# The recurrent cell's tanh as a sigmoid of twice the value, with other filler products and full rows

### Which function is being tuned?

```python
x = x + fp4_ffn(modulated(x, cond))          # layer 0: block-quantised products, no recurrence
x_proj = einsum('bli,ig->blg', x, Wk)        # layer 1
def step(carry, xp_t):
    c, h = carry
    f, o, g = split(xp_t + h @ Wr, 3)
    sf = sigmoid(f)
    c_new = c * sf + (1.0 - sf) * tanh(g)
    h_new = sigmoid(o) * tanh(c_new)
    return (c_new, h_new), h_new
x = x + routed_expert_mlp(hs)                # relu(relu(hs @ w1 + b1) @ w2 + b2) of the chosen expert
```

### What was edited?

The new state is kept as `(sigmoid(2c) - 0.5) * sigmoid(o)`, half of the former value, in half precision, and the scales of weights, projections and gates follow. The scan for the low part runs over 7 elements instead of 5, and that part is multiplied by a third copy of the weights, scaled down. The copy of the state to the history is two activations instead of one. In two products the rows that were left out are filled with zeros, so that they use all 128 rows: the last tile of the down projection (64 before) and the experts' bias (32 before). Filler products go from steps 33 to 39 of chunks 1 to 15 and one of two from step 49, where the other now stands behind the transposes; chunk 1 gets one more in each of steps 2 to 9 and 11.

```diff
-PARTS = ((HIGH, HIGH), (HIGH, LOW), (LOW, HIGH))
+R_PARTS = ((HIGH, HIGH), (HIGH, LOW), (LOW, DOWN))
...
-                rows = rows_of(f)
-                mm = pe.matmul(mm_b[:, :D], hq_t[:rows, f], wdown_t[:rows, f], ...)
+                mm = pe.matmul(mm_b[:, :D], hq_t[:, f], wdown_t[:, f], ...)
...
-        b2_s = sb("b2_s", [E, D])
+        b2_s = sb("b2_s", [P, D])
...
-        oh_t = sb("oh_t", [E, P])
+        oh_t = sb("oh_t", [P, P])
...
-                gf(HIGH, LOW, 0, 0)
-                g_of(HIGH, LOW, 1, 0)
+                gf(DOWN, LOW, 0, 0)
+                g_of(DOWN, LOW, 1, 0)
...
-                    idle(mm_b, 2 if s in (10, 12) else 1)
-                elif c and 33 <= s < 40:
-                    if s == 33 and m >= 1:
-                        pe.wait_ge(y_cut, m)
-                    idle(turn_b, 1)
-                elif c and n < CH and s in (49, 50):
-                    if s == 49:
-                        pe.wait_ge(x1_ready, n + 1)
-                    idle(mm_b, 2 if s == 49 else 1)
+                    idle(mm_b, 2 if s in (10, 12) or c == 1 else 1)
...
                     layer_one(n, s)
+                    if c and s in (49, 50):
+                        idle(mm_b, 1)
...
-                    act.activation(pace[:, m, :, 0], cells[:, m * B:(m + 1) * B, NODE - 1], ACT.Tanh).then_inc(tc_ready, 1)
+                    act.activation(pace[:, m, :, 0], cells[:, m * B:(m + 1) * B, NODE - 1], ACT.Sigmoid,
+                                   scale=2.0).then_inc(tc_ready, 1)
...
-                act.activation(hist[:, c % 2, :, :, s::STEPS]..., state[:, st % 2, :, :, :, 1]..., ACT.Copy)
+                act.activation(hist[:, c % 2, HIGH, :, s::STEPS], state[:, st % 2, HIGH, :, :, PLACE[HIGH]], ACT.Copy, scale=LIFT)
+                act.wait_ge(lo_ready, KD * (st + 1))
+                act.activation(hist[:, c % 2, LOW, :, s::STEPS], state[:, st % 2, LOW, :, :, PLACE[LOW]], ACT.Copy)
...
+            act.wait_ge(wr_high, 1)
+            act.activation(wr_h[:, DOWN], wr_h[:, HIGH], ACT.Copy, scale=1.0 / LIFT).then_inc(wr_down, 1)
...
-                v.scalar_tensor_tensor(state[:, at, HIGH, k, :, 1], pace[:, k, :, 1], H_SCALE, pace[:, k, :, 0], ALU.mult,
+                v.scalar_tensor_tensor(state[:, at, HIGH, k, :, PLACE[HIGH]], pace[:, k, :, 0], 0.5, pace[:, k, :, 1], ALU.subtract,
                                        ALU.mult).then_inc(hi_ready, 1)
...
-                    return t.rearrange("p b i -> p (b i)")[:, :B * TRIO - 1]
+                    return t.rearrange("p b i -> p (b i)")[:, :B * QUAD - 1]
```

More of the change, by code:

```diff
@@ L20 @@
 GATE_SCALE = W_SCALE * H_SCALE
+R_SCALE = 256.0
+R_GATE = R_SCALE / 2
+LIFT = 2 * H_SCALE
 FAR = 1e30
-HIGH, LOW = 0, 1
+HIGH, LOW, DOWN = 0, 1, 2
 PARTS = ((HIGH, HIGH), (HIGH, LOW), (LOW, HIGH))
+R_PARTS = ((HIGH, HIGH), (HIGH, LOW), (LOW, DOWN))
 NODE = 5
-TRIO = 3
+QUAD = 4
+PLACE = (1, 2)
 def build(nc, x, xt, condt, w_mod, w_gu, w_down, wk, wr, router, router_b, w1, b1, w2, b2, out):
@@ L75, in build @@
         wr_s = sb("wr_s", [P, KD, G3])
-        wr_h = sb("wr_h", [P, 2, KD, G3], F16)
+        wr_h = sb("wr_h", [P, 3, KD, G3], F16)
         w1_s = sb("w1_s", [P, KD * HID])
@@ L124, in build @@
         xp_o = sb("xp_o", [P, STEPS, W])
-        pace = sb("pace", [P, KD, B, TRIO])
-        state = sb("state", [P, 2, 2, KD, B, TRIO], F16)
+        pace = sb("pace", [P, KD, B, QUAD])
+        state = sb("state", [P, 2, 2, KD, B, QUAD], F16)
+        start = sb("start", [P, KD, B])
         fold = sb("fold", [P, W, NODE, 2])
@@ L149, in build @@
         in_x, in_xt = sem("in_x"), sem("in_xt")
-        consts, cleared, zeroed, ys_ready = sem("consts"), sem("cleared"), sem("zeroed"), sem("ys_ready")
+        consts, cleared, padded, zeroed, ys_ready = sem("consts"), sem("cleared"), sem("padded"), sem("zeroed"), sem("ys_ready")
         squared, var_done, var_ready, root_ready = sem("squared"), sem("var_done"), sem("var_ready"), sem("root_ready")
-        wr_high, wr_split = sem("wr_high"), sem("wr_split")
+        wr_high, wr_split, wr_down = sem("wr_high"), sem("wr_split"), sem("wr_down")
         w_high, w_split, scaled = sem("w_high"), sem("w_split"), sem("scaled")
@@ L232, in _ @@
             sp.dma_start(b1_s[:], b1).then_inc(in_small, 16)
-            sp.dma_start(b2_s[:], b2).then_inc(in_small, 16)
+            sp.wait_ge(padded, 1)
+            sp.dma_start(b2_s[:E], b2).then_inc(in_small, 16)
             sp.dma_start(w1_s[:], w1.rearrange("p k h -> p (k h)")).then_inc(in_w1, 16)
@@ L328, in down @@
                     pe.wait_ge(hq_kept, 2 * n + 2)
-                rows = rows_of(f)
-                mm = pe.matmul(mm_b[:, :D], hq_t[:rows, f], wdown_t[:rows, f], start=(f == 0), stop=(f == KF - 1))
+                mm = pe.matmul(mm_b[:, :D], hq_t[:, f], wdown_t[:, f], start=(f == 0), stop=(f == KF - 1))
                 if f == KF - 1:
@@ L355, in product @@
                     return pe.matmul(sums[:, :, :B], wr_h[:, w, k, g * D + m * P:g * D + (m + 1) * P],
-                                     state[:, s % 2, part, k, :, 1].unsqueeze(1).to_broadcast([P, REP, B]),
+                                     state[:, s % 2, part, k, :, PLACE[part]].unsqueeze(1).to_broadcast([P, REP, B]),
                                      start=False, stop=True, skip_group_check=True)
@@ L378, in recurrent @@
                 pe.wait_ge(lo_ready, KD * st + 1)
-                gf(HIGH, LOW, 0, 0)
-                g_of(HIGH, LOW, 1, 0)
+                gf(DOWN, LOW, 0, 0)
+                g_of(DOWN, LOW, 1, 0)
                 pe.wait_ge(lo_ready, KD * st + 2)
-                gf(HIGH, LOW, 0, 1).then_inc(gf_done, 1)
-                f_of(HIGH, LOW, 1, 0)
+                gf(DOWN, LOW, 0, 1).then_inc(gf_done, 1)
+                f_of(DOWN, LOW, 1, 0)
                 gf(HIGH, HIGH, 1, 1)
                 gf(LOW, HIGH, 1, 1)
-                gf(HIGH, LOW, 1, 1).then_inc(gf_done, 1)
+                gf(DOWN, LOW, 1, 1).then_inc(gf_done, 1)
                 if st == 0:
@@ L395, in recurrent @@
                 for m in range(KD):
-                    for a, w in PARTS:
+                    for a, w in R_PARTS:
                         for k in range(KD):
@@ L580, in _ @@
             pe.wait_ge(wr_split, 1)
+            pe.wait_ge(wr_down, 1)
             idle(turn_b, 20)
@@ L663, in keep_xp @@
                                        xp_banks[g][:, m * P:(m + 1) * P].rearrange("p (b t) -> p b t", b=B).unsqueeze(1)
-                                       .to_broadcast([P, 2, B, STEPS]), ACT.Copy, scale=2 * GATE_SCALE)
+                                       .to_broadcast([P, 2, B, STEPS]), ACT.Copy, scale=2 * R_GATE)
                 else:
@@ L668, in keep_xp @@
                     a = act.activation(dst, xp_banks[g].rearrange("p (m b t) -> p m b t", m=KD, b=B), ACT.Copy,
-                                       scale=GATE_SCALE)
+                                       scale=R_GATE)
                 if m != 0:
@@ L679, in gate_functions @@
                                    gates[:, m, col:col + 3 * B].rearrange("p (q b) -> p b q", b=B), ACT.Sigmoid,
-                                   scale=1.0 / GATE_SCALE).then_inc(gf_ready, 1)
+                                   scale=1.0 / R_GATE).then_inc(gf_ready, 1)
                 for m in range(KD):
@@ L683, in gate_functions @@
                     act.activation(pace[:, m, :, 1], gates[:, 2 + m, col:col + B], ACT.Sigmoid,
-                                   scale=1.0 / GATE_SCALE)
+                                   scale=1.0 / R_GATE)
                     act.wait_ge(c_ready, KD * st + m + 1)
-                    act.activation(pace[:, m, :, 0], cells[:, m * B:(m + 1) * B, NODE - 1], ACT.Tanh).then_inc(tc_ready, 1)
+                    act.activation(pace[:, m, :, 0], cells[:, m * B:(m + 1) * B, NODE - 1], ACT.Sigmoid,
+                                   scale=2.0).then_inc(tc_ready, 1)
             def keep_onehot(m):
@@ L690, in keep_onehot @@
                 act.activation(oh_tb[:E], turn_a[:E, :P], ACT.Copy)
-                act.activation(oh_t[:], turn_a[:E, :P], ACT.Copy).then_inc(oht_ready, 1)
+                act.activation(oh_t[:E], turn_a[:E, :P], ACT.Copy).then_inc(oht_ready, 1)
             def hidden(m, q, part, bk=None):
@@ L712, in keep_state @@
             def keep_state(st):
+                c, s = divmod(st - 1, STEPS)
+                act.wait_ge(hi_ready, KD * (st + 1))
+                act.activation(hist[:, c % 2, HIGH, :, s::STEPS], state[:, st % 2, HIGH, :, :, PLACE[HIGH]], ACT.Copy, scale=LIFT)
                 act.wait_ge(lo_ready, KD * (st + 1))
-                c, s = divmod(st - 1, STEPS)
-                act.activation(hist[:, c % 2, :, :, s::STEPS].rearrange("p a k b -> p (a k) b"),
-                               state[:, st % 2, :, :, :, 1].rearrange("p a k b -> p (a k) b"), ACT.Copy).then_inc(hist_kept, 1)
```

(28 more changed lines are left out.)

### Where does the old version spend its time?

One profiled execution on the slowest core, in us unless ns is written; L12 is line 12 of the kernel. 1 busy time (PEld: TensorE's weight loads), 2 busy tenths in 40 slices (PEclk: granted clock), 3 DMA queues, 4 the chain that ended last, 5 costly groups with the idle time before them and its releaser, 6 DMA issues.

```text
span 1688.9 us, 100732 instructions
## 1 busy us (share of the span) xinstructions
PE 1615.6 (96%) x41341; PEld 1350.9 (80%) x41341; DVE 1328.6 (79%) x8590; ACT 1149.6 (68%) x7851; POOL 11.5 (1%) x12
## 2 busy tenths in 40 slices
PE   2699999999999999999999999999999999999998
PEld 1477788888878888888888888888888888888786
DVE  8688887878878787887878788787878878787674
ACT  1267776776767677676767767676776767667674
POOL 2000000000000000000000000000000000000000
PEclk7799899999999999999999999999999999999998
DMA  5000000000000000000000000000000000000000
GB/s 206 7 4 10 4 4 10 4 13 4 14 4 4 14 4 13 4 13 4 4 13 4 13 4 14 4 4 13 4 14 4 13 4 4 10 7 4 7 4 8
DMA packets 9581, 21.01 MB, mean 12 GB/s; under 512 B 1536, under 2 KB 7712, under 8 KB 8864
## 3 DMA queue, kind: packets, MB, share of 16 engines
q1 hardware_dynamic: 9120, 14.58, 2.5%
HBM read 12.48 MB, written 2.10 MB: 9 GB/s over the span
## 4 chain that ended last, share of the span: by engine, by line
PE 88%; DVE 5%; ACT 5%; issue 1%; DMA 0%; SPq 0%; DVEq 0%
PE gates L355 57%; PE mm_b L497 4%; PE mm_a L311 3%; PE mm_b L330 3%; PE turn_b L436 3%; PE turn_b L497 3%; ACT fold L678 3%; PE mm_b L426 3%; PE mm_a L426 3%; PE mm_a L344 2%; PE mm_b L311 2%; DVE state L919 1%; ACT pace L683 1%; PE mm_a L279 1%; PE mm_b L344 1%
## 5 line engine op out<-in xcount | busy, mean ns | idle before, releaser
L355 PEld LDWEIGHTS gates<-state,wr_h 128*128 128x128 f16 x36864 | 1027.6, 96 | 224.2 <-DVE state L919 200.0
L355 PE MATMUL gates<-state,wr_h 128*128 128x24 f16 x36864 | 1118.8, 178 | 21.4 <-DVE state L919 7.1
L678 ACT ACTIVATE fold<-gates 128x6 f32<-128x6 f32 x2048 | 364.6, 178 | 455.4 <-PE gates L355 432.9
L938 DVE TENSOR_TENSOR_SCAN cells<-fold 128x10 f32<-128x10 f32 x2048 | 364.6, 179 | 231.2 <-ACT fold L678 186.7
L919 DVE SCALAR_TENSOR_TENSOR state<-pace 128x2 f16<-128x2 f32 x2048 | 340.8, 167 | 89.0 <-ACT pace L686 3.1
L686 ACT ACTIVATE pace<-cells 128x2 f32<-128x2 f32 x2048 | 396.0, 205 | 0.2
L683 ACT ACTIVATE pace<-gates 128x2 f32<-128x2 f32 x2048 | 337.3, 165 | 0.0
L927 DVE TENSOR_TENSOR_SCAN state<-pace,state 128x5 f16<-128x5 f32 x2048 | 303.7, 169 | 0.0
L716 ACT ACTIVATE hist<-state 128x8 f16<-128x8 f16 x1024 | 226.2, 221 | 0.3 <-DVE state L927 0.3
L953 DVE COPY fold<-cells 128x4 f32<-128x4 f32 x1024 | 165.0, 161 | 0.0
L436 PE MATMUL turn_b<-w_h,hid_h 128*128 128x256 f16 x768 | 126.1, 276 | 0.8 <-DVE hid_h L988 0.8
(11 more groups left out here) (161 smaller groups left out, 1142.8 us busy)
## 6 DMA issues: line engine op xcount, KB each, us to landing
w_s<-in_w SPq DMA_DIRECT2D x2, 2048.0 KB, 14.6
xt_s<-in_xt SPq DMA_DIRECT2D x16, 128.0 KB, 2.4
x_s<-in_x SPq DMA_DIRECT2D x16, 128.0 KB, 2.0
out<-y_s SPq DMA_DIRECT2D x16, 128.0 KB, 2.0
wq_s<-in_w_gu SPq DMA_DIRECT2D x3, 384.0 KB, 6.7
wr_s<-in_wr SPq DMA_DIRECT2D x1, 768.0 KB, 8.7
wk_s<-in_wk SPq DMA_DIRECT2D x1, 768.0 KB, 9.8
wq_s<-in_w_down SPq DMA_DIRECT2D x2, 352.0 KB, 9.3
```

Source lines behind the costliest of these rows:

```text
L355: return pe.matmul(sums[:, :, :B], wr_h[:, w, k, g * D + m * P:g * D + (m + 1) * P], state[:, s % 2, part, k, :, 1].unsqueeze(1).to_broadc ...
L678: act.activation(fold[:, m * B:(m + 1) * B].rearrange("p b i q -> p b (i q)")[:, :, 4:7], gates[:, m, col:col + 3 * B].rearrange("p (q b) ...
L938: v.tensor_tensor_scan(cells[:, m * B:(m + 1) * B].rearrange("p b i -> p (b i)"), half[:, :, 0], half[:, :, 1], 0.0, ALU.subtract, ALU.mul ...
```

### How fast was the old version?

| | before |
|---|---|
| time, median of 3 (lowest to highest) | 1684.02 us (1684.0 to 1687.04) |
| profiled execution: its own time / its span | 1690.63 us / 1688.9 us |
| mean granted TensorE clock | 0.966 |
| busy: PE, weight loads, DVE, ACT | 96%, 80%, 79%, 68% of the span |
| chain that ended last, by engine | PE 88%, DVE 5%, ACT 5% |
| step's products L355, 36,864 | 178 ns each |
| tanh of the cell L686, 2,048 | 205 ns each |
| sigmoid of o L683, 2,048 | 165 ns each |
| scan for the low part L927, 2,048 | 169 ns each |
| copy of the state to the history L716, 1,024 | 221 ns each |

### What did the forecast say?

The prediction took each step to be bound by a loop through four engines' instructions, left unchanged in length. Its sum was 1684 - 13 - 1.5 + 1.5, about 1671 us, between 1662 and 1686.

### What happened to the run time?

Faster: a run takes 1.2% less time than it did.

| | before | changed |
|---|---|---|
| time, median (lowest to highest), timed side by side | 1684.94 us (1684.0 to 1687.04) | 1664.26 us (1664.14 to 1664.51) |
| ratio, 95% interval | | 0.9876 [0.9859, 0.9893] |
| span of the profiled execution | 1688.9 us | 1662.6 us |
| mean granted TensorE clock | 0.966 | 0.982 |

The account below looks back on a forecast made before the run.

Parts of the forecast that it names:

- full rows keep it at 2.4 GHz: TensorE around steps 48 to 50, chunks 2 to 14: clock stays up, saving 1.0 of 1.15 us per fall, 13 us.
- The rival: Steps 33 to 39: fillers, not rows, matter; clock falls there, 1.15 us in 15 chunks, about 1700 us; slower had 0.20.
- The loop as long as it was: Step's loop through four engines: tanh becomes sigmoid, longer low-part scan stays hidden behind twelve other products; nothing gained.
- The smaller terms: Steps 33 to 39 save 1 to 2 us, history copy fits idle ScalarE time, third weights copy adds perhaps 1.5 us.
- For steps 33 to 39: Steps of about 1.52 us with their filler may reach 1.51, saving 1 to 2 us in 15 chunks.
- The third copy of the weights: Ahead of the first step, it adds perhaps 1.5 us.
- The second history copy: ScalarE has room even where fullest: 0.11 us idle between the experts' activations and the next sigmoid.

### Why was the prediction right, and where its sum was short?

**The main cause.** The kernel got faster mainly because TensorE's clock no longer falls. Before, it fell to 1.2 GHz for 3.4 us behind steps 47 and 48 in each of chunks 2 to 14; in those two steps the last tile of the down projection filled 64 of 128 rows and the experts' bias 32. The forecast was that full rows keep it at 2.4 GHz and save 1.0 us in 13 chunks, 13 us. Steps 49 to 51 got 14.0 us shorter in those chunks, of 26.3 us between the two traces. With full rows as the only edit to the kernel before, all 13 falls were gone, these steps were 13.0 us shorter, and the time went from 1689.68 to 1673.3 us; with the two products on few rows again in the changed kernel, 7 of the 13 came back and it took 1674.07 us. The Trainium skill, page "TensorE: Matmul & The Clock Gate", section "What's actually happening", says that the low clock is the default and that activity releases it; that the falls come behind two steps that use fewer rows fits that. Either product alone could be on few rows without a fall in its one trace. And no run separates the rows from the wait of 0.12 us that each of these products brings with it (below): full rows take away both, so which of the two lets the clock fall is not shown.

**The rival.** The forecast named the removal of fillers from steps 33 to 39 as the way to a slower kernel, since the clock might fall there too. It did not: those steps are at 2.4 GHz without fillers (granted clock 1.00), as steps 24 to 31 had been. With the old fillers put back the time was 1666.06 us, hardly another one than the 1664.26 us without them.

**"The loop as long as it was" was the step that failed.** The forecast gave nothing to the change in the cell. For the tanh that was right: 205 ns as a tanh, 206 as a sigmoid of twice the value, and with the layout alone changed and the tanh still in place a plain step (24 to 31 of chunks 1 to 14) took 1517.6 ns, where kernels with the sigmoid had 1516.6 to 1517.8. The Trainium skill, page "ScalarE: Activation LUTs", section "Step-by-step: what each stage is for", has the throughput the same for every function, and these two durations agree. But the state's elements moved from three to four places, and the products read them faster. Before, 18 of a step's 36 products took 183 ns, and the others 173 but for two that start behind a wait. The 18 are those that read the high part's second half and the low part's first half. Those are the two pairs which in a layout of 12 bytes a pair straddle a boundary of 16 bytes, if the tile begins on one; in one of 16 bytes a pair none does. The products behind them came 26 to 27 ns apart instead of 25. With the layout alone changed, all 18 took 173 ns and a plain step was 5.3 ns shorter (1517.6 instead of 1522.8), 5 to 6 us over the 1,024 steps. That the boundary is the reason is read from which products were slow; no run moved the tile and left the distance of the elements as it was. The Trainium skill, page "SBUF — State Buffer", section "Door 1: The DMA port swizzle", has SBUF lines of 16 bytes with a penalty for each access that goes on to a new one; which products were slow agrees with it.

**The second term that was missing** is what products on few rows cost by themselves. Steps 47 and 48 lasted 1.65 and 1.64 us at the full clock, and the forecast took these rows to matter to the clock alone. With either product alone on few rows, with no fall, its step took 1.63 us instead of 1.51 to 1.52, 0.12 us each. These steps were 3.5 us shorter in the run with full rows alone, and 3.7 us in the changed kernel. In the trace with the bias on 32 rows, the weight load of 128 rows that follows a step's 36 loads begins 0.07 us before they end, and the one of 32 rows 0.03 us after. The Trainium skill, page "TensorEngine Tiling (Array Packing)", section "Key Properties", has "Mode switching requires drain" for a change of the tiling mode; a load that waits looks like it, but that a product on fewer rows is such a change is not shown here.

**The smaller terms.** For steps 33 to 39 the forecast was 1 to 2 us, from steps of about 1.52 us; they lasted 1.535 us on average and 1.2 us were saved, but most of it is the layout: with the fillers back they were only 0.3 us longer in all. The fall at the start of chunk 1, for which the sum had nothing, is gone with the extra fillers there; it lasted 10.2 us but cost only 0.5. The third copy of the weights was to cost 1.5 us ahead of the first step, and that stretch got 0.5 us shorter. The second history copy was free, as forecast: plain steps with two copies are no longer than those of the kernel with the new layout and one. Put together, 1671 us was too high because two savings of 4 to 6 us each were not in the sum. The falls, its largest term, were sized right in the trace: 13 us forecast, 13.0 us with full rows alone. The timed difference of 20.7 us is less than the 26.3 us of these terms in the traces, so the timed kernel before lost less than its traced execution; from which term is not shown.

**What stays open.** Why some chunks fall and others do not with the same instructions is not shown beyond this: all 25 falls in chunks 2 to 14, of the three kernels that have any, began 3.2 to 4.4 us behind the start of step 47, and the same steps kept the full clock in other chunks. That the kernel before took 1684 to 1692 us in timed runs may come from the number of its falls. Of the fourteen executions of it timed beside the six other kernels, the one of 1684.63 us had a mean granted clock of 0.983, and the thirteen of 1688.51 to 1691.59 us had 0.966 to 0.981. That agrees and does not show it: the changed kernel had 0.982 and 0.994 in executions of 1664.31 and 1664.14 us.

### What carries over to other kernels?

Where a kernel's clock falls at the same place of every round, look for products on few rows just ahead of it: here filling the rows with zeros cost no time that the runs show, and removed both the falls and the 0.12 us that each such product added to its step. Where products of one form take two durations, look at where their operands lie: here a wasted place, which kept the two elements that a product reads within 16 bytes, was worth 5 to 6 us. A fall is not priced by its length: one of 10.2 us at the start of chunk 1 cost 0.5 us, and one of 3.4 us behind step 48 cost 1.0 us. And a change that only shifts steps can move time through the clock: compare falls chunk by chunk before giving the difference to the edit.

### What did the runs show of the hardware that was not expected?

A product of 24 columns took 173 or 183 ns by where the two half-precision elements that it reads lay: 183 for half of the products with elements three places apart, 173 for all with four. A product on 32 or 64 of 128 rows lengthened its step by 0.12 us at the full clock, without any change in the columns. The clock fell behind two such products in neighbouring steps in 13, 7 or 5 of 13 chunks (one trace of each of three kernels), and behind one of them alone in none (one trace each of two).
